# Cosine tiles as two 64-row products, two transfers on GpSimd's queue, the next stage's weights loaded later

### Which function is being tuned?

```python
qn = jnp.linalg.norm(qq, axis=-1)            # qq, kq: 8 features a token and head
kn = jnp.linalg.norm(kq, axis=-1)
dots = jnp.einsum('bnsq,bntq->bnst', qq, kq)
fid = dots / jnp.maximum(qn[..., :, None] * kn[..., None, :], EPS_COS)
qw = fid * (1.0 + 0.1 * jnp.sin(fid * jnp.pi))
cw = jnp.einsum('bnsd,bntd->bnst', Q, K) / np.sqrt(HD).astype(np.float32)
aw = RATIO * qw + (1.0 - RATIO) * cw
probs = jax.nn.softmax(aw, axis=-1)
heads = jnp.einsum('bnst,bntd->bnsd', probs, V)
```

### What does the change do?

- A cosine tile drops the ninth pair of parts (the two lowest), which leaves 64 rows. Columns 0 to 511 use rows 0 to 63 of the array, columns 512 to 1023 rows 64 to 127, each with its own copy of the queries' features. No zero rows are left, so the clearing of the tiles goes.
- The features of one head come in 12 transfers rather than 6.
- `load_v` and `store_att` are issued by GpSimd rather than SyncE.
- The weights of the next stage are issued after the second last pair's loads, not ahead of all pairs.
- `att_out` no longer starts at 16; the first `normalize` skips its wait, so VectorE's pair 1 stands outside the loop.

```diff
-        fk = [take(S // 2).bitcast(BF16) for _ in range(2)]
+        fk = [take(S // 4).bitcast(BF16) for _ in range(2)]
...
         def load_f(sp, g, hh):
             gh = 2 * g + hh
-            for rep in range(3):
-                sp.dma_start(fq[hh][rep * 24:rep * 24 + 24, :],
-                             fq_planes[:, bass.ds(gh, 1), :, :].rearrange("l o d n -> l (o d) n")).then_inc(f_in[hh], 16)
-                sp.dma_start(fk[hh][rep * 24:rep * 24 + 24, :],
-                             fk_planes[rep, bass.ds(gh, 1), :, :].rearrange("o d n -> (o d) n").partition_broadcast(3)).then_inc(f_in[hh], 16)
+            for c in range(2):
+                for rep, n in enumerate((3, 3, 2)):
+                    at = 64 * c + rep * 24
+                    sp.dma_start(fq[hh][at:at + n * NQ, :],
+                                 fq_planes[0:n, bass.ds(gh, 1), :, :].rearrange("l o d n -> l (o d) n")).then_inc(f_in[hh], 16)
+                    sp.dma_start(fk[hh][at:at + n * NQ, :],
+                                 fk_planes[rep, bass.ds(gh, 1), :, c * 512:(c + 1) * 512].rearrange("o d n -> (o d) n").partition_broadcast(n)).then_inc(f_in[hh], 16)
...
-        F_IN, C_IN = 6 * 16, 8 * 16
+        F_IN, C_IN = 12 * 16, 8 * 16
...
-            def pair_sp(g, first=False, last=False):
+            def pair_sp(g, last=False):
...
-                if not first:
-
-                    sp.wait_ge(pv_made, 4 + 4 * g)
-                    load_v(g)
...
-                if not first:
-                    store_att(g - 1)
-
-            sp.wait_ge(rows_cleared, 4)
+
             for hh in range(2):
                 load_f(sp, 0, hh)
             for hh in range(2):
                 load_c(sp, 0, hh)
-            load_v(0)
-
+            pair_sp(0)
+            with sp.Fori(1, PAIRS - 1) as g:
+                pair_sp(g)
             for dst, src in ((w1, rows(t["L0_attn_W1"])), (w2, rows(t["L0_attn_W2"])), (wm, rows(t["L0_attn_Wm"])),
...
-            pair_sp(0, first=True)
-            with sp.Fori(1, PAIRS - 1) as g:
-                pair_sp(g)
             pair_sp(PAIRS - 1, last=True)
-            store_att(PAIRS - 1)
-            sp.wait_ge(att_out, 16 * (PAIRS + 1))
+            sp.wait_ge(att_out, 16 * PAIRS)
             meet(sp, 2)
...
-            for a in fq + fk:
-                pool.memset(a, 0.0).then_inc(rows_cleared, 1)
-
             pool.memset(fold, 0.0).then_inc(fold_made, 1)
...
+            def load_v(g):
+                pool.dma_start(v_pair, v_pairs[bass.ds(g, 1)].rearrange("o (t p) d -> p (o t) d", p=P)).then_inc(v_in, 16)
+
+            def store_att(g):
+                pool.wait_ge(att_made, 2 + 2 * g + 2)
+                pool.dma_start(att_pairs[bass.ds(g, 1)].rearrange("o (t p) d -> p (o t) d", p=P), att_s).then_inc(att_out, 16)
+
+            load_v(0)
+            with pool.Fori(1, PAIRS) as g:
+                pool.wait_ge(pv_made, 4 + 4 * g)
+                load_v(g)
+                store_att(g - 1)
+            store_att(PAIRS - 1)
             meet(pool, 2)
...
                         for c in range(2):
-                            last = pe.matmul(bank(2 * (u % 2) + c), fq[hh][:, st * P:(st + 1) * P],
-                                             fk[hh][:, c * 512:(c + 1) * 512], start=True, stop=True)
+                            last = pe.matmul(bank(2 * (u % 2) + c), fq[hh][64 * c:64 * c + 64, st * P:(st + 1) * P],
+                                             fk[hh][64 * c:64 * c + 64, :], start=True, stop=True)
                         last.then_inc(score_made, 1)
```

More of the change, by code:

```diff
@@ L156, in build_program @@
         share = take(S)
+        o += S // 2
         prefetched = o
@@ L380, in build_program @@
         stage = sem("stage")
-        rows_cleared = sem("rows_cleared")
         score_made = sem("score_made")
@@ L1304, in _ @@
             dve.sem_inc(att_made, 2)
-            dve.sem_inc(att_out, 16)
             def evac_dve(g, k, h):
@@ L1311, in evac_dve, with normalize @@
                                 bank(4 + h).rearrange("p (t n) -> p t n", t=4)).then_inc(evac[h], 1)
-            def normalize(g, hh):
+            def normalize(g, hh, first):
                 dve.wait_ge(folded, 4 + 4 * g + 2 * hh + 2)
                 dve.wait_ge(rinv_made, g + 1)
-                dve.wait_ge(att_out, 16 * (g + 1))
+                if not first:
+                    dve.wait_ge(att_out, 16 * g)
                 dve.tensor_tensor(att_s[:, :, hh * HD:(hh + 1) * HD],
@@ L1350, in sin_dve, with exp_dve @@
                             evac_dve(g - 1, k, h)
-            def exp_dve(g, prev=True, own=True):
+            def exp_dve(g, prev=True, own=True, second=False):
                 for u in range(UNITS):
@@ L1364, in exp_dve @@
                     if prev and u in NORMS:
-                        normalize(g - 1, NORMS[u])
+                        normalize(g - 1, NORMS[u], second)
                 if own:
@@ L1377, in _ @@
             exp_dve(0, prev=False)
-            with dve.Fori(1, PAIRS) as g:
+            sines_dve(1)
+            exp_dve(1, second=True)
+            with dve.Fori(2, PAIRS) as g:
                 sines_dve(g)
```

### Where does the old version spend its time?

One profiled execution on the slowest core, in us unless ns is written; L12 is line 12 of the kernel. 1 busy time (PEld: TensorE's weight loads), 2 busy tenths in 40 slices (PEclk: granted clock), 3 DMA queues, 4 the chain that ended last, 5 costly groups with the idle time before them and its releaser, 6 DMA issues.

```text
span 2240.6 us, 29565 instructions
## 1 busy us (share of the span) xinstructions
PE 1842.3 (82%) x8787; PEld 1069.2 (48%) x8787; DVE 1416.0 (63%) x2541; ACT 1115.9 (50%) x1620; POOL 312.2 (14%) x224
## 2 busy tenths in 40 slices
PE   7975799999999999997699999964879795639883
PEld 5641355555555555454455565432464644425551
DVE  4875688888888888884466777534475546311113
ACT  3545799999999999995211111112424141111113
POOL 0000000000000000000111112002322535322232
PEclk9985899999999999998699999976989798859997
DMA  4653321211111211111511010000010201033345
GB/s 127 173 145 94 95 67 57 63 63 62 63 61 64 65 61 61 63 50 47 180 29 47 9 47 22 26 29 0 19 38 19 77 14 57 12 108 95 95 99 164
DMA packets 184125, 149.47 MB, mean 67 GB/s; under 512 B 89416, under 2 KB 155840, under 8 KB 184069
## 3 DMA queue, kind: packets, MB, share of 16 engines
q1 hardware_dynamic: 175716, 140.15, 20.4%
q0 software_dynamic: 7680, 8.56, 2.0%
q10 hardware_dynamic: 672, 0.07, 0.0%
HBM read 94.44 MB, written 54.44 MB: 66 GB/s over the span
## 4 chain that ended last, share of the span: by engine, by line
PE 40%; issue 24%; DVE 16%; ACT 9%; POOL 5%; SPq 4%; DMA 1%; DVEq 1%; POOLq 0%; ACTq 0%
PE banks L1883 8%; PE banks L2198 5%; PE banks L1828 5%; DVE arena L1343 4%; PE banks L1841 4%; PE banks L2058 4%; ACT arena L953 3%; PE banks L1863 3%; DVE arena L1359 3%; PE banks L2204 2%; DVE arena L1431 2%; ACT arena L932 1%; PE banks L1852 1%; PE banks L2096 1%; POOL x_by_expert L757 1%
## 5 line engine op out<-in xcount | busy, mean ns | idle before, releaser
L1343 DVE SCALAR_TENSOR_TENSOR arena<-arena,banks 128x1024 f32<-128x1024 f32 x256 | 310.1, 1219 | 69.8 <-ACT arena L953 59.1
L1359 DVE CUSTOM_DVE_ANT_0 arena<-arena,banks 128x1024 f32<-128x1024 f32 x256 | 306.9, 1219 | 24.1 <-PE banks L1883 8.6
L967 ACT ACTIVATE arena<-arena 128x1024 f32<-128x1024 f32 x256 | 291.9, 1144 | 21.5 <-DVE arena L1359 19.7
L953 ACT ACTIVATE arena<-banks 128x1024 f32<-128x1024 f32 x256 | 261.5, 1028 | 51.0 <-PE banks L1863 37.6
L1883 PE MATMUL banks<-arena 128*128 128x512 bf16 x1024 | 259.3, 384 | 22.2 <-DVE arena L1359 12.1
L1828 PEld LDWEIGHTS banks<-arena 128*128 128x128 f32 x2048 | 231.8, 141 | 91.0 <-issue 64.6
L1828 PE MATMUL banks<-arena 128*128 128x128 f32 x2048 | 270.8, 275 | 3.5 <-ACT arena L932 1.3
L2058 PE MATMUL banks<-arena 128*128 128x512 f32 x448 | 212.1, 635 | 23.9 <-ACT arena L1072 9.6
L1863 PE MATMUL banks<-arena 128*128 128x512 bf16 x512 | 161.0, 398 | 45.3 <-DVE arena L1343 23.6
L932 ACT ACTIVATE arena<-banks 128x512 f32<-128x512 f32 x336 | 191.6, 600 | 12.5 <-PE banks L1828 12.5
L1991 PE MATMUL banks<-arena 128*128 128x512 f32 x384 | 172.3, 600 | 3.5 <-ACT arena L1025 3.5
(11 more groups left out here) (227 smaller groups left out, 2525.2 us busy)
## 6 DMA issues: line engine op xcount, KB each, us to landing
arena<-in_L_attn_x SPq DMA_DIRECT2D x16, 512.0 KB, 4.9
arena<-q_planes SPq DMA_DIRECT2D x64, 128.0 KB
arena<-k_planes SPq DMA_DIRECT2D x64, 128.0 KB
q_planes<-arena SPq DMA_DIRECT2D x16, 384.0 KB, 2.9
k_planes<-arena SPq DMA_DIRECT2D x16, 384.0 KB, 4.4
arena<-q_planes SPq DMA_DIRECT2D x32, 192.0 KB
arena<-k_planes SPq DMA_DIRECT2D x32, 192.0 KB
arena<-fq_planes SPq DMA_DIRECT2D x96, 48.0 KB
```

Of the source, the lines that this page charges most:

```text
L953: act.activation(sn[u % 2], bank(2 * (u % 2), 2), ACT.Sin, scale=SIN_SCALE).then_inc(sin_made, 1)
L967: act.activation(logits[:, u, :], logits[:, u, :], ACT.Exp, scale=-1.0, bias=nmax[:, u:u + 1], accum_out=rsum[:, u:u + 1]).then_inc(exp_ma ...
L1343: dve.scalar_tensor_tensor(out=logits[:, u, :], in0=sn[u % 2], scalar=10.0, in1=bank(2 * (u % 2), 2), op0=ALU.add, op1=ALU.mult).then_inc( ...
L1359: dve.tensor_tensor_reduce(out=logits[:, u, :], in0=logits[:, u, :], in1=bank(2 * (u % 2), 2), scale=1.0, scalar=3.0e38, op0=ALU.add, op1= ...
```

### What were the times without the change?

| what | value |
|---|---|
| time, median of 3 runs | 2242.69 us (2242.14 to 2243.28) |
| the profiled execution: time; span | 2242.32 us; 2240.6 us |
| busy over the span: PE, DVE, ACT, POOL | 82%, 63%, 50%, 14% |
| 500 to 780 us (steady pairs): PE, DVE, ACT busy of 280 us | 267.32, 248.08, 265.33 us |
| granted TensorE clock, 500 to 780 us; 150 to 220 us | 1.00; 0.59 |
| memset of the feature tiles on POOL (L681) | 169.52 to 173.15 us |
| first cosine product of pair 0; of pair 1 | 180.61 us; 243.50 us |
| chain that ended last, whole span: PE, issue, DVE, ACT | 40%, 24%, 16%, 9% |

### What happened to the run time?

Run time went down by 0.71%.

The changed kernel took 2228.68 us (median of four executions, 2221.04 to 2229.47), the kernel before 2242.53 us beside it: a ratio of 0.9929, 95% interval 0.991 to 0.9948, so 0.7% faster. The profiled execution is the one of 2221.04 us, with a span of 2219.5 us. It is the shortest of the four: behind the attention stage, where the code is the same, it took 1173.7 us, for 1178.5 us in the profile of before, and over all traces of this study that stretch lies between 1173.7 and 1181.0 us. So totals scatter by some us for reasons outside the change, and what the change did is read inside the attention stage.

The account below looks back on a forecast made before the run. In a steady pair no engine was seen to wait long, with ScalarE's idle time capping the gain. 2242.7 us less 11 (row groups), less 5 (start), plus 2 (last store) gave about 2229 us, range 2213 to 2241.

Parts of the forecast that it names:

- the weights' place in the queue: Start of attention stage: with the next stage's weights issued late, TensorE's 11.21 us wait for pair 1's features goes.
- The price of doubled feature loads at the start: Pair 0: 12 more issues at 0.77 us, 9.2 us, less 3.63 us of clearing, delay its coordinate loads about 5.5 us.
- net gain of 5 us at the start: Stage's start: pair 1's 11.21 us wait removed, less about 5.5 us of later coordinate loads, nets about 5 us.
- this delay lands on the path: Pair 0's second half already waited for a coordinate load at 220.50 us, so the about 5.5 us delay counts.
- The mis-sized term: Stage's start: clearing of the tiles falls away, counted as 3.63 us saved against 9.2 us of added feature-load issues.
- Two row groups: Steady pairs: a cosine tile's two products overlap, 0.15 to 0.2 us less a tile; 0.7 us a pair, 11 us in all.
- a small cost of switching: Steady pairs: each switch between row groups and full-height products may hold back a weight load; no separate size given.
- only part of TensorE's saving arrives: Steady pairs: TensorE saves 2.4 to 3.2 us a pair, of which 0.7 us was taken as gain.
- the 1.4 us a pair: Steady pairs: ScalarE can gain at most its own idle time, put at about 1.4 us a pair.
- Values through GpSimd's queue: Steady pairs: some 8.7 us between the product freeing the values (547.50 us) and the one needing them (557.19 us) suffice.
- The feared 1 us a pair: Rival: GpSimd's value loads exceed 8.7 us, pairs start 1 us late, row groups give nothing: about 2255 us; slower 0.12.
- The last store through GpSimd: End of the attention stage: the last store's slower queue costs an estimated 2 us.

### Why was the prediction right?

The time and its parts came out near the forecast: 2229 us were predicted and 2228.68 us measured, and 2224.36 us when the same kernel was run again, so that the agreement to 0.3 us is in part luck. Inside the attention stage the change saved 16.5 us (892.6 to 876.1 us); two gains make it, and one price is paid out of them.

- **Main cause, the weights' place in the queue.** The forecast was that pair 1 no longer waits 11 us for features which sat behind the next stage's weights. Moving only the weights in the kernel before gave a ratio of 0.9942 (11 us of 2242), and the start of the stage, up to the first pair's reciprocal, shrank from 93.8 to 81.7 us. The whole stage took 880.6 us with that, so the weights alone bring 12.0 of the 16.5 us, and all the rest of the change only 4.5 us net. Putting only the weights back into the changed kernel took the whole gain away (1.0006). The 12.1 us at the start are a little more than the gap of 11.21 us. The clock fits: behind the gap it was granted 0.51 over 243.5 to 248.2 us before, and 1.00 over 240 to 262 us with the weights moved; that this makes the whole difference is not shown.
- **The price of doubled feature loads at the start.** A net gain of 5 us at the start was predicted: 11.2 us less 5.5 us by which pair 0's coordinates would come later. The net was 6.2 us, but both terms were too small and nearly cancelled, which is luck. The gross gain is some 12.7 us rather than 11.2 us (with late weights and the queue move, but full-height tiles and six feature loads, the start took 81.1 us). The price is 6.5 us (87.6 for 81.1 us): 24 loads begin 172.28 us and end 190.75 us, so coordinates start 8 us later, and pair 0's score products wait 4.55 and 3.83 us for them. (The forecast that this delay lands on the path rested on a wait of only 0.17 us in the kernel before; that it landed is right all the same.) The mis-sized term is the clearing of the tiles: its 3.63 us were counted in full as a saving, but SyncE first waits for a flag that VectorE computes (until 171.49 us in the trace after), and its first load moved only from 3.67 to 2.55 us behind the stage's start.
- **Two row groups** (a tile's two products side by side in rows 0 to 63 and 64 to 127). 0.7 us a pair, 11 us in all, was predicted, from an estimated 0.15 to 0.2 us less a tile and a small cost of switching; measured were 0.73 us a pair, 10.9 us. A tile's two products take 0.39 us for 0.60 us. With both products in one row group a pair took 52.55 us, with full-height tiles 51.44 us, with two groups 50.73 us: the switch of height costs 1.1 us a pair, the overlap gives 1.8 us. That only part of TensorE's saving arrives also holds: the work behind a tile begins 0.13 us sooner at ten tiles of a pair and 0.21 us sooner at six, which would be 2.6 us a pair (an estimate from single tiles), and 0.7 us arrive. ScalarE's wait for cosine tiles fell from 16.5 to 9.5 us in 600 us, 0.6 us a pair, nearly the whole gain. That ScalarE's idle time is what caps it is argued and not shown. ScalarE is busy 575.0 of 600 us (567.3 us before), but in the chain of waits of the changed kernel, 480 to 590 us, TensorE's lines make some 51% and ScalarE's 13%. And the 1.4 us a pair that was taken for ScalarE's idle time is its wait for cosine tiles alone; all its idle time was 32.7 of 600 us, 2.8 us a pair.
- **Values through GpSimd's queue.** That the 8.7 us between the product that frees the values' buffer and the one that needs the next values would be enough was right, by little: the value load takes 6.6 us from issue to landing (2.9 us from SyncE's queue), and its user starts 7.8 us after the issue. The feared 1 us a pair did not appear.
- **What the prediction did not see** is what the queue move is for. It priced the doubled feature loads only at the start. In the steady pair they fill SyncE's queue so far that values and heads no longer fit: with only these put back on SyncE the kernel took 2258.72 us, 16 us more than before, at 52.79 us a pair, and SyncE's queue, which in the changed kernel still waits some 5 us a pair, had no such wait left. With six feature loads a head the same move gave nothing (2229.95 us with late weights and the move, 2231.32 us with late weights alone, both 0.9942). So the move is no gain of its own but the condition under which the row groups gain.
- **The end.** The last store through GpSimd was given 2 us; from the last reciprocal to the next stage it was 27.6 us for 26.9 us. From the last store's issue to the next step it was 3.4 us for 2.6 us.

So the likely sum by parts for the stage: weights, with the queue move, 12.7 us, row groups 10.9 us in the steady pairs less 6.5 us at the start, less 0.6 us at the end, 16.5 us. In whole time the two measurements gave 13.9 and 18.7 us in the median; identical code behind the stage varied between 1173.7 and 1181.0 us, which covers the difference.

### What carries over to other kernels?

Read a transfer queue like an engine: add up its issues over one round of the loop, since a part that doubles them can turn the queue into the limit, and a move to another queue that looks like tidying may be what pays for it. Transfers that nobody needs yet belong behind those that the next step waits for. Splitting a short contraction into two row groups pays only when the two products really overlap, for switching the height held up the next weight load here: compare the distance to the next product, not the busy time of the one that got faster.

### What did the runs show of the hardware that was not expected?

- The issue of a feature load on SyncE's queue costs about the same whatever it moves: one of 48 KB took 0.73 to 0.79 us before, those of 48, 32, 24 and 16 KB after took 0.66 to 0.78 us (pair 0's, behind the very first). So splitting such a load in two nearly doubles its price there. It does not hold for every load: the issues of pair 0's coordinate loads behind them (64 to 192 KB each) took 2.52 us for the first four and 8.47 us for the third four, which move the same sizes.
- 64-row products without overlap are dearer in this loop than 128-row ones of the same columns (52.55 for 51.44 us a pair), though a single product takes 0.38 us in both: the weight load of the transposes starts 0.53 us behind a tile's first cosine product rather than 0.23 us, and the transposes themselves 0.53 us rather than 0.45 us. The weight load of the narrow products with the values (form 128\*32) starts 0.53 us behind it in both.
- A load of 256 KB in 1,024 rows of 256 bytes issued by GpSimd occupied it for only 0.88 us, yet landed 6.6 us after its issue, for 2.9 us from SyncE's queue. The Trainium skill's fit for this path, in DMA: Bandwidth & Descriptors, Anatomy of one DMA — SWDGE (gpsimd) path, gives 2.6 us for that size (an estimate from its formula); the trace differs, and the 6.6 us decide. With the stores of the same size it was the other way round: 5.9 us in the median from GpSimd, 11.6 us from SyncE's queue, where each was issued behind coordinate loads; whether that is the cause is not shown.
